# Tie marks of a token ranking made on GpSimd instead of VectorE

**Profiler page.** How to read it: one execution, slowest core, us unless ns; L and a number is a source line. 1 busy time by engine, 2 the same in 40 slices (tenths; PEclk the granted TensorE clock), 3 DMA queues, 4 the chain that set the end, 5 groups by cost and what they waited for, 6 DMA issues and landing times.

```text
span 474.1 us, 10676 instructions
## 1 busy us (share of the span) xinstructions
PE 363.4 (77%) x4182; PEld 273.0 (58%) x4182; DVE 272.3 (57%) x692; ACT 228.2 (48%) x558; POOL 138.4 (29%) x239
## 2 busy tenths in 40 slices
PE   0756897799999966968899998058079688999960
PEld 0434665577777656745677777032077466787750
DVE  3485785698989867279916211333872998141112
ACT  2544795799999945421145441075543112344410
POOL 2545120112212142001660455360030025504460
PEclk9995998999999987565999999559655659999995
DMA  7799999998998986000114441500000001144416
GB/s 184 136 217 227 129 229 217 108 100 105 97 117 100 128 268 197 1 0 1 47 46 109 148 139 52 165 28 1 0 1 0 1 7 41 52 116 146 132 55 185
DMA packets 76909, 47.80 MB, mean 101 GB/s; under 512 B 44314, under 2 KB 72506, under 8 KB 76764
## 3 DMA queue, kind: packets, MB, share of 16 engines
q1 hardware_dynamic: 74508, 42.95, 47.3%
q0 software_dynamic: 2368, 4.41, 2.8%
HBM read 34.55 MB, written 16.35 MB: 107 GB/s over the span
## 4 chain that ended last, share of the span: by engine, by line
PE 42%; DVE 28%; DMA 14%; SPq 6%; ACT 4%; issue 3%; POOL 2%; POOLq 0%; DVEq 0%
DMA hidden<-in_padrow 8%; PE psum L1082 7%; PE psum L1062 5%; PE psum L1012 5%; DVE ranking L741 5%; DVE ranking L743 5%; PE psum L904 3%; PE psum L1003 3%; DVE pTa L647 3%; PE psum L868 3%; PE psum L898 3%; DMA k_stack<-parts 2%; SPq L216 2%; DVE st L580 2%; PE psum L1099 2%
## 5 line engine op out<-in xcount | busy, mean ns | idle before, releaser
L463 ACT ACTIVATE pr<-psum,negm 128x192 f32<-128x192 f32 x256 | 87.2, 431 | 8.4 <-DVE negm L624 7.2
L624 DVE TENSOR_REDUCE negm<-psum 128x4 f32<-128x768 f32 x64 | 61.0, 955 | 20.8 <-PE psum L898 20.7
L410 POOL DMA_INDIRECT ex_out<-yg,number x42 | 39.5, 940 | 63.4 <-DVE yg L797 54.2
L405 POOL DMA_INDIRECT ex_in<-xn,slot_i x32 | 33.0, 1032 | 81.6 <-DVE slot_i L760 73.1
L510 ACT ACTIVATE hidden<-psum,b 128x512 f32<-128x512 f32 x32 | 22.0, 688 | 72.1 <-PE psum L1003 72.1
L857 PE MATMUL psum<-ident,xn 128*128 128x128 f32 x64 | 16.3, 405 | 40.1 <-ACT xn L434 28.6
L434 ACT ACTIVATE xn<-x,ln_shift,ln_rstd 128x128 f32<-128x128 f32 x64 | 26.3, 483 | 42.7 <-DVE ln_shift L591 42.5
L647 DVE COPY pTa<-psum 128x512 f32<-128x512 f32 x64 | 43.9, 686 | 5.2 <-PE psum L906 3.2
L527 ACT ACTIVATE hidden<-psum,b 128x320 f32<-128x320 f32 x56 | 29.5, 527 | 34.2 <-PE psum L1062 33.7
L904 PE MATMUL psum<-ident,pr 128*128 128x128 f32 x256 | 42.7, 291 | 3.4 <-DVE pTa L647 2.9
L898 PE MATMUL psum<-hidden,qt 113*64 113x192 bf16 x512 | 35.1, 263 | 13.0 <-DMA hidden<-in_padrow 11.0
(11 more groups left out here) (161 smaller groups left out, 653.0 us busy)
## 6 DMA issues: line engine op xcount, KB each, us to landing
hidden<-k_stack SPq DMA_DIRECT2D x32, 288.0 KB
w<-in_W SPq DMA_DIRECT2D x32, 256.0 KB, 3.1
qt<-q_stack SPq DMA_DIRECT2D x16, 192.0 KB
ex_in<-in_empty SPq DMA_DIRECT2D x2, 1128.8 KB, 9.1
hidden<-ex_out SPq DMA_DIRECT2D x8, 256.0 KB, 4.0
xg<-ex_in SPq DMA_DIRECT2D x28, 64.5 KB, 2.4
hidden<-in_band_k SPq DMA_DIRECT2D x4, 384.0 KB
q_stack<-parts SPq DMA_DIRECT2D x4, 384.0 KB, 5.6
```

The costliest lines, as they stand in the source:

```text
L405: nc.gpsimd.indirect_dma_start(ex_in[f], bass.IndirectOffsetOnAxis(ap=slot_i[:, t:t + 1], axis=0), xn[:, t, :], None).then_inc(S["scattere ...
L410: nc.gpsimd.indirect_dma_start(ex_out[f], bass.IndirectOffsetOnAxis(ap=number[0:m, e, j:j + 1], axis=0), yg[0:m, e % 2, j, :], None).then_ ...
L463: ins = nc.scalar.activation(pr[:, b, h, KEYS * p:KEYS * (p + 1)], bank[2 * b + h][:, KEYS * p:KEYS * (p + 1)], ACT.Exp, bias=negm[:, b, j ...
L624: V.tensor_reduce(negm[:, b, :].rearrange("p (h g) -> p h g", h=HALF), psum[:, 2 * b:2 * b + 2, 0:2 * KEYS].rearrange("p h (g k) -> p h g ...
```

**Old kernel.**

| what | value |
|---|---|
| median of 3 runs | 478.08 us (477.88 to 481.75) |
| span of the profiled execution | 474.1 us |
| PE, DVE, ACT, POOL busy | 77%, 57%, 48%, 29% |
| ranking of the first expert layer, compares | from 205.6 us to about 235 us |
| ranking of the second expert layer, compares | from 369.7 us to about 399 us |
| DVE busy in 205 to 213 us, 213 to 226 us | 7.89 of 8.00 us, 12.76 of 13.00 us |
| PE busy in 205 to 213 us, 213 to 226 us | 4.56 us, 10.73 us |
| POOL busy in 205 to 213 us, 213 to 226 us | 0.00 us, 1.86 us |
| PE clock granted in 205 to 213, 213 to 226, 226 to 238 us | 0.69, 0.54, 1.00 of full speed |

**Task.**

```python
capacity = int(math.ceil(T / E * CAPACITY_FACTOR))
probs = jax.nn.softmax(tokens @ router_w.T, axis=-1)
top1_idx = jnp.argmax(probs, axis=-1)
top1_prob = jnp.max(probs, axis=-1)
order = jnp.lexsort((-top1_prob, top1_idx))      # by expert, then by falling probability, ties by index
...
keep_sorted = pos_in_group < capacity
...
return jnp.where(keep, top1_idx, 0)
```

**Change tried.** VectorE no longer writes `ties`. GpSimd writes them for all 16 tiles, into a buffer with a place for each tile, as soon as the whole of `prow` is there: in each chunk of four tiles four comparisons (`is_equal`), a wait for them, and one multiplication with the mask over the four tiles. After it a semaphore tells TensorE that the chunk's ties are ready. These instructions stand in GpSimd's program ahead of the scatters of the same layer.

```diff
-        ties = sb("ties", [P, 4, P], BF16)
+        ties = sb("ties", [P, NT, P], BF16)
...
             def experts(f):
                 S = f_sems[f]
+
+                pool.wait_ge(S["prow"], NCH // 2)
+                pool.wait_ge(S["prow_v"], NCH // 2)
+                for c in range(NCH):
+                    own = slice(TPC * c, TPC * (c + 1))
+                    for t in range(TPC * c, TPC * (c + 1)):
+                        ins = nc.gpsimd.tensor_scalar(ties[:, t, :], prow[:, P * t:P * (t + 1)], prob[:, t:t + 1], None, ALU.is_equal)
+                    step(ins)
+                    nc.gpsimd.tensor_tensor(ties[:, own, :], ties[:, own, :], earlier[:].unsqueeze(1).to_broadcast([P, TPC, P]), ALU.mult).then_inc(S["ties"], 1)
...
                         ins = V.tensor_scalar(mine[:, own:], their[:, own:], prob[:, t:t + 1], None, ALU.is_le)
-                    if t // TPB == n:
-                        ins = V.scalar_tensor_tensor(ties[:, u % 4, :], prow[:, P * t:P * (t + 1)], prob[:, t:t + 1], earlier[:], ALU.is_equal, ALU.mult)
                     ins.then_inc(S["before"], 1)
...
                     if t // TPB == n:
                         i = t % TPB
-                        ins = mm(bank[2 + n][:, E * i:E * (i + 1)], ties[:, u % 4, :], ohb[:, t, :], start=False, stop=t == NT - 1, skip_group_check=True)
+                        pe.wait_ge(S["ties"], t // TPC + 1)
+                        ins = mm(bank[2 + n][:, E * i:E * (i + 1)], ties[:, t, :], ohb[:, t, :], start=False, stop=t == NT - 1, skip_group_check=True)
```

More of the change, by code:

```diff
@@ L166, in build @@
         f_sems = [{n: sem(f"{n}_{f}") for n in (
-            "logits", "lg", "exp_in", "exp", "prob", "prow_t", "prow", "prow_v", "before", "count", "slot", "scattered", "g_in0", "g_in1", "g_in2",
+            "logits", "lg", "ties", "exp_in", "exp", "prob", "prow_t", "prow", "prow_v", "before", "count", "slot", "scattered", "g_in0", "g_in1", "g_in2",
             "h0", "r0", "y0", "ysb0", "x0", "gt", "gT", "number", "h", "r", "y", "yg", "yg_out0", "yg_out1", "x")}
```

**Forecast.** Both rankings were taken as bound by VectorE's compares. Per layer, 9.5 us exposed of GpSimd's 14 us minus 4.2 us removed loses about 5 us, both layers 10 to 11 us: 488.5 us predicted, range 471 to 499 us.

**Outcome.** New time over old: 1.0116, so slower.

The changed kernel takes 483.63 us (median of 14 runs, 480.31 to 487.18) against 478.08 us before (median of 14). The ratio is 1.0116 with a 95% interval of 1.0088 to 1.0144, so it is slower by 1.2%, 5.5 us.

A forecast was written before the change was run, and what follows sets the result against it.

The forecast's parts named there:

- the engines would disturb each other: In both rankings, VectorE's compares and GpSimd's marks slow each other; if they take turns, most of 14 us per layer is added.
- What was removed: VectorE's chain in both rankings: 16 tie marks of 0.26 us gone per layer, 4.2 us, 8.4 us in all.
- it arrives whole at the end: End of each ranking: VectorE's last compare lets TensorE go on with expert 0, so a change in the compares arrives whole.
- What was added, alone: GpSimd's marks: 4 x 0.56 + 0.1 + 1.1 = 3.5 us per chunk of four tiles, 14 us per layer.
- how much of GpSimd's 14 us is exposed: VectorE's 23.5 us of compares per layer: 9 to 10 us of GpSimd's 14 us taken as exposed, about 5 us lost net.
- The wait at the first chunks: Compares 4 and 8 need chunks 0 and 1: VectorE there at 3.2 and 6.4 us, GpSimd at 3.5 and 7.0, nearly level.
- It took GpSimd for idle: GpSimd during the rankings: idle there before the change, so the added marks lie on an idle engine.

**Why the prediction had the direction right and the size too large.**

The forecast was 488.5 us, 10.4 us more than before; measured were 483.63 us, 5.5 us more.

- **The main cause.** GpSimd's marks and VectorE's compares slow each other when they run together. From the start of a layer's first compare to the start of its last one VectorE took 31.2 us in the changed kernel and 24.4 us with no marks at all: 6.8 us are the price of the marks on GpSimd, and taking them off VectorE saved only 4.3. That it is not only a wait for marks is shown by the kernel in which GpSimd makes them and nobody reads them: it took 30.3 us for the same stretch. With only half of them made, unread, it was 26.8 us. GpSimd needed 14.3 us for a layer's marks alone and 22.1 us beside the compares. That the engines would disturb each other was what the forecast rested on, and it held.
- **What one instruction costs the other.** With the marks unread, each multiply, of 1.16 to 1.47 us, held one VectorE operation that began behind it up by 0.86 to 0.89 us. In the changed kernel one that began 0.12 us behind a 128x1024 compare left this at 0.75 us and took 1.65 us itself. The Trainium skill's page "SBUF — State Buffer", section "Who interferes with whom", says that a VectorE instruction in a 2-port mode (one that also takes the SBUF ports shared with GpSimd), or with two SBUF inputs against a reading GpSimd instruction, and a GpSimd instruction exclude each other for the whole of the one that started first. The trace agrees for the multiplies. For the marks the measurement decides otherwise: one of 0.60 us cost VectorE at most 0.14 us on average, so it does not shut VectorE out for its whole length.
- **What was removed.** The forecast took 16 x 0.26 = 4.2 us per layer off VectorE's chain; with the ties left out altogether the stretch of the compares shrank by 4.3 and 4.0 us in the two layers. That term held. The claim that it arrives whole at the end did not: TensorE came only 3.7 and 2.4 us earlier to the tokens of expert 3, and that kernel took 471.7 us instead of 469.7. In the second layer 0.6 us of the difference is a wait for the tokens scattered by GpSimd; what the rest is stays open.
- **What was added, alone.** 3.5 us per chunk of four tiles were forecast, and 3.56 us measured when nothing else ran.
- **The step that failed: how much of GpSimd's 14 us is exposed.** The forecast let the two engines take turns for most of it and put 9 to 10 us on the compares. The changed kernel's compares take 31.2 us against 24.4 us without ties, so 6.8 us were exposed (6.9 in the second layer). More than half of the marks' work does overlap; what shuts VectorE out is mainly the multiplies. Against the kernel before the compares took 2.4 and 2.9 us more, and TensorE came to the tokens of expert 3, behind everything that the ranking can delay, 3.1 and 3.3 us later, about 6 us in all, close to the measured 5.5. The forecast had 10.4.
- **The wait at the first chunks.** The forecast had it small, 3.5 and 7.0 us for GpSimd against 3.2 and 6.4 for VectorE, if undisturbed. In fact the chunks came 5.1 and 10.3 us after their start, and VectorE stood idle for 3.3 us. But the wait is not a cost of that size: with the tie matmuls moved to the end of each half the idle time went, but for 1.0 us in the second layer, the compares shrank by 1.5 and 0.8 us, and the kernel took 484.0 us, no less.
- **What the forecast left out.** It took GpSimd for idle, but there the scatters follow: before the change the first one started 18.2 us after the first compare, with over 10 us of compares to come. In the changed kernel it is 23.3 us, and the last one starts at 44.5 us instead of 41.4. Two things hold them back, and they end within 0.2 us of each other: the marks ahead of them in GpSimd's program, and the slots, which VectorE has ready only after 22.4 us. In the trace of the changed kernel TensorE has no wait for tokens, as the slow compares cover the delay. The delay is enough by itself, though: with no ties at all and the scatters held back to nearly the same time (the last one at 43.9 us) the kernel took 486.4 us, with TensorE waiting up to 5.4 us at once for tokens. So faster compares alone would not have saved the change. Marks at their undisturbed 14.3 us would not have delayed the scatters, the first of which started 16.1 us after the first compare in the kernel without ties.

Not tried: the marks without their multiply, which would price the marks alone, and all four chunks with the scatters on time, which would part the two costs.

**What to carry to other kernels.**

Work moved from VectorE to GpSimd beside a dense run of VectorE compares on SBUF is not free even when no one waits for it: price it by what it does to VectorE's own instructions, and look for a stretch in which VectorE is idle. A queue has a second price, what stands behind the new work in it; here that was the scatters, and it alone could have cost the whole loss (486.4 us with them held back and no marks made). When a wait is seen in a trace, ask what the awaited engine gains from it before counting it as lost time: removing 3.3 us of waiting gained nothing.

**What was not expected of the hardware.**

- The two kinds of GpSimd instruction interfere very differently. A multiply of two bf16 operands, 128x512, alone 1.16 us, held VectorE up by 0.86 to 0.89 us whatever began behind it, even an operation on 128x8. A comparison of 128x128 with a scalar, alone 0.60 us, cost VectorE at most 0.14 us and was itself stretched to 0.95 us in the median.
- Once TensorE had stood idle for 5.4 us behind the held scatters, its next work was slower too: the granted clock was 0.58 of full speed in the stretch from 258 to 264 us there, and 1.00 from 257 to 263 us in the kernel with unread marks, where it had waited 1.1 us. The next 16 matmuls with expert weights took 2.35 + 2.39 us in the latter and 5.81 us with the scatters held, so some 1.1 us of that kernel's loss in the first layer is the clock's. In the second layer, after waits of 5.0 and 0.8 us, they took 7.17 us, where the kernel before, at 1.00, took 4.52. A short wait is not always free of this: in the second layer of the kernel with unread marks, behind waits of 1.0 and 0.9 us, the clock was 0.50 from 427 to 430 us and the 16 matmuls took 6.19 us. What parts this case from the first layer, where it stayed at 1.00, is open. The windows of the first layer with the scatters held (us, PE busy, PEld, DVE, ACT and POOL busy, granted clock, DMA share, GB/s), the row of its chain, and the window and row of the second layer with unread marks:

```profile
250.00:258.00 8.00, 2.60 (x24) 2.41 (x23) 5.41 (x22) 0.00 (x0) 2.87 (x3) 0.89 0.23 62
258.00:264.00 6.00, 5.42 (x15) 3.31 (x16) 2.80 (x20) 2.31 (x5) 0.00 (x0) 0.58 0.52 132
...
260.44 5.81 PE psum L1058 x16
```

```profile
427.00:430.00 3.00, 3.00 (x7) 1.82 (x7) 1.88 (x11) 1.24 (x3) 0.00 (x0) 0.50 0.64 179
...
426.73 6.19 PE psum L1066 x16
```
